# A transformer decoder layer on eight cores: plain fp32 products and tiled self-attention in place of split ones, with a new order on every engine

### What does this kernel compute?

```python
x = x + attn(layernorm(x), Wq, Wk, Wv, Wo)        # 32 query heads, 8 key heads of 16, rope, causal, 128 rows
x = x + xattn(layernorm(x), ctx, Wq, Wk, Wv, Wo)  # 32 query heads, 8 key heads of 128; keys: 128 rows of ctx, 128 of x
x = x + einsum("bsi,oi->bso", layernorm(x), dequantise4(weight_q4, weight_scale)) + bias

# inside xattn, with kv = concatenate([context, latents])
q, k, v = rms_norm(latents @ Wq), rms_norm(kv @ Wk), kv @ Wv      # Wq 512 x 4096, Wk and Wv 512 x 1024
out = (softmax(q k^T / sqrt(128)) v) @ Wo                          # Wo 4096 x 512
```

### What does the change do?

All eight chunks of cross-attention keys and values are made with one plain fp32 matmul for each chunk of 128 input rows, from unsplit weights in four buffers. Of the four head rows of Wo of each j, two stay split and two are multiplied plainly. Self-attention's scores go in four row tiles of 32 rows, its values in four column tiles of 32, both in plain fp32; the masks' matmuls come ahead of the scores. VectorE scales the queries by their RMS before they are transposed, so the bias product and ScalarE's raw copy are gone. Wo has three raw buffers, and every engine's order of work is written out step by step.

```diff
-MADE = ((0, 0), (0, 1), (1, 0), (1, 1), (0, 2), (1, 2), (0, 3), (1, 3))
-MULTIPLIED = {2: 4, 3: 5, 4: 6, 5: 7}
-ENDED = {0: 3, **MULTIPLIED}
+MADE = ((0, 0), (0, 1), (0, 2), (0, 3), (1, 0), (1, 1), (1, 2), (1, 3))
+BUFFERS = {"wq": 2, "wo": 3}
+SLOTS = {"wq": 4, "wo": 2}
+PLAIN = {"wq": ((),) * XKVH, "wo": ((2, 3),) * XKVH}
...
-        ctxT = split("ctxT", [P, C, S])
+        ctxT = sb("ctxT", [P, C, S])
         stats, moments, rstd = sb("stats", [P, 3, 6]), sb("moments", [P, 3, 2]), sb("rstd", [P, 3])
-        raw_wkv = [sb(f"raw_wkv{i}", [P, 2, C, 2 * XD]) for i in range(2)]
-        wkv = [split(f"wkv{i}", [P, 2, C, 2 * XD]) for i in range(2)]
-        raw = {k: [sb(f"raw_{k}{i}", [P, 4, D]) for i in range(2)] for k in ("wq", "wo")}
-        parts = {k: [split(f"{k}{i}", [P, 4, D]) for i in range(2)] for k in ("wq", "wo")}
+        wkv = [sb(f"wkv{i}", [P, 2, C, 2 * XD]) for i in range(PAIRS)]
+        raw = {k: [sb(f"raw_{k}{i}", [P, 4, D]) for i in range(BUFFERS[k])] for k in ("wq", "wo")}
+        parts = {k: [split(f"{k}{i}", [P, SLOTS[k], D]) for i in range(2)] for k in ("wq", "wo")}
...
+        a_v, a_kb, a_qT = sb("a_v", [P, KVH, 2 * HD]), sb("a_kb", [P, 2, S]), sb("a_qT", [P, G, S])
+        a_pT = [raw["wo"][0][:].rearrange("p c (h s) -> p c h s", s=S),
+                raw["wo"][2][:].rearrange("p c (h s) -> p c h s", s=S) if BUFFERS["wo"] == 3 else sb("a_pT1", [P, 4, 4, S])[:]]
...
+            def load_weights(kind, j):
+                i, before = j % BUFFERS[kind], j - BUFFERS[kind]
+                if (kind, j) == ("wq", 1):
+                    sp.wait_ge(aq_ps, 2)
+                if (kind, j) == ("wo", 0):
+                    sp.wait_ge(apv_ps, 1)
...
+                if before >= 0:
+                    for c, done in enumerate(lo_ok[kind]):
+                        if is_split(kind, before, c):
+                            sp.wait_ge(done, splits(kind, before, c))
+                    if PLAIN[kind][before]:
+                        sp.wait_ge(q_ps if kind == "wq" else y_ps, before + 1 if kind == "wq" else 2 * (before + 1))
+                sp.dma_start(raw[kind][i][:].rearrange("p c n -> p (c n)"), io["x_" + kind][j]).then_inc(raw_in[kind][i], 16)
...
+            load_x()
+            load_self_keys_values()
+            load_self_queries(0)
+            load_self_queries(1)
+            load_tables()
+            load_weights("wq", 0)
+            load_keys_values(0)
+            load_context()
+            load_self_output()
+            load_weights("wq", 1)
+            load_keys_values(1)
+            load_keys_values(2)
+            load_keys_values(3)
+            load_weights("wo", 0)
+            load_weights("wo", 2)
+            load_weights("wq", 2)
+            load_weights("wo", 1)
+            load_weights("wq", 3)
+            load_weights("wq", 4)
+            load_last_weights()
...
+            load_bias()
...
+            def keys_blocked():
+                dve.wait_ge(akT_ps, 1)
+                dve.wait_ge(parity_ok, 1)
+                dve.tensor_tensor(a_kb[:], ps_t[:, 0:S].unsqueeze(1).broadcast_to([P, 2, S]),
+                                  parity[:].unsqueeze(2).broadcast_to([P, 2, S]), ALU.mult).then_inc(akb_ok, 1)
...
+            def queries_scaled(j):
+                dve.wait_ge(q_rms_ok, j + 1)
+                wait(dve, qT_ps, j)
+                dve.tensor_tensor(q_raw[:].rearrange("p (g d) -> p g d", g=XG), ps_q[:].rearrange("p (g d) -> p g d", g=XG),
+                                  q_rms[:].unsqueeze(2).broadcast_to([P, XG, XD]), ALU.mult).then_inc(q_ok, 1)
...
+            def output_full(j):
+                some = full_heads(j)
+                dve.wait_ge(o_ps, j + (2 if j == LAST else 1))
+                if j < LAST and split_heads(j):
+                    dve.wait_ge(o_hi, groups(split_heads, j))
+                wait(dve, y_ps, 2 * j)
+                source = ps_q[:, 0:2 * S] if j == LAST else ps_o[:, some[0] * S:]
+                dve.tensor_copy(oT_full[:, some[0]:, :].rearrange("p g s -> p (g s)"), source).then_inc(o_full, 1)
...
+            def masked(n):
+                pe.wait_ge(consts, 3)
+                wait(pe, aexp_ok, n - 3)
+                if n == 2:
+                    pe.wait_ge(akb_ok, 1)
+                    pe.wait_ge(axT_act, 1)
+                if n == 3:
+                    pe.wait_ge(rotated_q, 1)
+                pe.matmul(a_ps_s[n % 4][:], ident16[:], mask[:].rearrange("p t s -> p (t s)"), start=True, stop=False)
...
+            def scores(b, g):
+                pe.wait_ge(aqT_ok, b + 1)
+                pe.wait_ge(akb_ok, 1)
+                for r in range(4):
+                    rows = slice(32 * r, 32 * (r + 1))
+                    mm = pe.matmul(a_ps_s[r][:, 2 * g * S:2 * (g + 1) * S], a_qT[rows, 2 * b + g, :],
+                                   a_kb[rows].rearrange("p i s -> p (i s)"), start=False, stop=g == 1)
+                    if g == 1:
+                        mm.then_inc(as_ps, 1)
...
+            def values(b):
+                for done in apT_ok:
+                    pe.wait_ge(done, 2 * b + 2)
+                pe.wait_ge(av_ok, 1)
+                for i in range(2):
+                    for r in range(4):
+                        mm = pe.matmul(ps_o[32 * r:32 * (r + 1), 2 * b * S:2 * (b + 1) * S], a_v[:, 2 * r + i, :],
+                                       a_pT[b][:, r].rearrange("p (g i) s -> p g i s", i=2)[:, :, i, :], start=i == 0, stop=i == 1)
...
+                rows = xnT if t else ctxT
+                mm = pe.matmul(kv_bank(n)[:].rearrange("p (h w) -> p h w", h=2), rows[:, c, :], wkv[i][:, :, c, :],
+                               start=c == 0, stop=c == C - 1)
...
+            def project_output(j, g):
+                if j == 0 and g == 0:
+                    pe.wait_ge(x_ok, 1)
+                if is_split("wo", j, g):
+                    pe.wait_ge(o_lo, groups(split_heads, j))
+                    pe.wait_ge(lo_ok["wo"][g], splits("wo", j, g))
+                    weight = parts["wo"][j % 2]
                     mm = split_matmuls(pe, ps_y[:], [(oT[0][:, g, :], oT[1][:, g, :], weight[0][:, g, :], weight[1][:, g, :])],
+                                       start=j == 0 and g == 0, stop=j == LAST and g == XG - 1)
+                else:
+                    pe.wait_ge(o_full, groups(full_heads, j))
+                    weights_in(pe, "wo", j)
+                    mm = pe.matmul(ps_y[:], oT_full[:, g, :], raw["wo"][j % BUFFERS["wo"]][:, g, :],
+                                   start=j == 0 and g == 0, stop=j == LAST and g == XG - 1)
...
+            warm_up()
+            masked(0)
+            masked(1)
+            self_rows_transposed()
+            self_keys_values()
+            self_queries(0)
+            self_keys_transposed()
+            self_queries(1)
+            self_queries_transposed(0)
+            masked(2)
+            masked(3)
+            scores(0, 0)
+            scores(0, 1)
+            keys_values(0, 0)
+            keys_values(0, 1)
+            keys_values(0, 2)
+            masked(4)
+            masked(5)
+            self_queries_transposed(1)
+            keys_values(0, 3)
+            masked(6)
+            masked(7)
+            probs_transposed(0)
+            probs_transposed(1)
+            scores(1, 0)
+            probs_transposed(2)
+            probs_transposed(3)
+            scores(1, 1)
+            keys_transposed(0)
+            values(0)
+            keys_values(1, 0)
+            keys_values(1, 1)
+            probs_transposed(4)
+            probs_transposed(5)
+            keys_values(1, 2)
+            probs_transposed(6)
+            probs_transposed(7)
+            keys_values(1, 3)
+            values(1)
+            keys_values(2, 0)
...
+            keys_transposed(2)
+            cross_rows_transposed()
+            keys_values(3, 3)
...
+            cross_scores(5, 0)
+            cross_scores(5, 1)
+            project_output(3, 0)
+            project_output(3, 1)
+            cross_values(4, (0, 1, 2, 3))
+            project_output(3, 2)
+            project_output(3, 3)
+            cross_probs_transposed(5, 0)
+            cross_probs_transposed(5, 1)
+            queries(7, 0)
+            queries_transposed(6)
+            keys_transposed(7)
+            project_output(4, 0)
+            queries(7, 1)
+            queries(7, 2)
+            queries(7, 3)
...
```

More of the change, by code:

```diff
@@ L204, in made, with is_split, splits, groups @@
             return MADE.index((rows, pair)) + 1
+        def is_split(kind, j, c):
+            return c not in PLAIN[kind][j]
+        def splits(kind, j, c):
+            return sum(is_split(kind, i, c) for i in range(j + 1))
+        def groups(some, j):
+            return sum(bool(some(i)) for i in range(j + 1))
+        def split_heads(j):
+            return [g for g in range(XG) if is_split("wo", j, g)]
+        def full_heads(j):
+            return [g for g in range(XG) if not is_split("wo", j, g)]
```

(356 more changed lines are left out.)

1080 lines of the change are left out of this document (509 added, 571 removed).

### What did one profiled run look like?

How to read it: one execution, slowest core, us unless ns; L and a number is a source line. 1 busy time by engine, 2 the same in 40 slices (tenths; PEclk the granted TensorE clock), 3 DMA queues, 4 the chain that set the end, 5 groups by cost and what they waited for, 6 DMA issues and landing times.

```text
span 177.9 us, 2653 instructions; the slowest of 8 cores (173.3 to 177.9 us)
## 1 busy us (share of the span) xinstructions
PE 153.2 (86%) x765; PEld 120.7 (68%) x765; DVE 134.9 (76%) x253; ACT 107.8 (61%) x357; POOL 114.2 (64%) x116
## 2 busy tenths in 40 slices
PE   6794999789989975949999999999983996959984
PEld 6563668675766854738887886887863785828762
DVE  0448696861558478998998998998999999694344
ACT  2005599912377589597499499499228965662200
POOL 1817488860547789866319909909973999998040
PEclk9998799999999999988999999999998799996999
DMA  6898940067994920680299156067060008100001
GB/s 126 203 317 265 352 162 2 2 236 204 265 309 179 368 94 0 199 274 4 29 299 329 55 192 282 0 184 287 4 236 0 0 0 255 42 2 4 0 0 59
DMA packets 5822, 25.89 MB, mean 146 GB/s; under 512 B 1072, under 2 KB 2352, under 8 KB 3120
## 3 DMA queue, kind: packets, MB, share of 16 engines
q1 hardware_dynamic: 5808, 25.73, 44.7%
HBM read 25.46 MB, written 0.26 MB: 145 GB/s over the span
## 4 chain that ended last, share of the span: by engine, by line
DVE 25%; PE 18%; issue 15%; ACT 15%; POOL 13%; DMA 12%; ACTq 0%; DVEq 0%; POOLq 0%; SPq 0%
DMA raw_wq<-in_x_wq 10%; PE ps_y L51 7%; DVE neg_max L653 4%; ACT p L457 4%; ACT wq_hi L481 4%; DVE wq_lo L217 4%; DVE p L664 3%; POOL p L357 3%; DVE qT_lo L647 2%; ACT q_squares L443 2%; POOL wkv_lo L232 2%; DVE pT_lo L669 2%; PE ps_p L917 2%; POOL raw_wo L357 2%; PE ps_s L51 2%
## 5 line engine op out<-in xcount | busy, mean ns | idle before, releaser
L217 POOL TENSOR_TENSOR wo_lo<-raw_wo,wo_hi 128x512 fp32r<-128x512 f32 x32 | 48.6, 1539 | 2.6 <-DVE wo_hi L210 2.6
L457 ACT ACTIVATE p<-ps_s,bias,q_rms 128x256 f32<-128x256 f32 x32 | 17.8, 564 | 18.7 <-DVE bias L657 18.7
L217 DVE TENSOR_TENSOR wq_lo<-raw_wq,wq_hi 128x512 fp32r<-128x512 f32 x26 | 20.8, 825 | 2.0 <-ACT wq_hi L481 1.5
L481 ACT ACTIVATE wq_hi<-raw_wq 128x512 fp32r<-128x512 f32 x32 | 20.0, 661 | 2.6 <-DMA raw_wq<-in_x_wq 2.6
L917 PE MATMUL ps_p<-ident,p 128*128 128x128 f32 x60 | 10.2, 297 | 12.5 <-DVE p L664 10.4
L917 PEld LDWEIGHTS ps_p<-ident,p 128*128 128x128 f32 x60 | 6.9, 146 | 16.4 <-DVE p L664 14.3
L305 POOL TENSOR_TENSOR k_rms<-k_mean,rms_eps 128x2 f32<-128x2 f32 x8 | 3.3, 417 | 22.8 <-ACT k_squares L422 22.8
L664 DVE TENSOR_TENSOR p<-p,inv 128x512 f32<-128x512 f32 x16 | 15.9, 991 | 0.6
L51 PE MATMUL ps_y<-wo_hi,oT_hi 128*128 128x512 f32 x32 | 15.5, 485 | 0.2 <-DVE oT_lo L675 0.2
L51 PE MATMUL ps_y<-wo_lo,oT_hi 128*128 128x512 f32 x32 | 14.1, 439 | 0.0
L51 PE MATMUL ps_y<-wo_hi,oT_lo 128*128 128x512 f32 x32 | 14.0, 438 | 0.0
(11 more groups left out here) (253 smaller groups left out, 474.0 us busy)
## 6 DMA issues: line engine op xcount, KB each, us to landing
raw_wq<-in_x_wq SPq DMA_DIRECT2D x8, 1024.0 KB, 8.3
raw_wo<-in_x_wo SPq DMA_DIRECT2D x8, 1024.0 KB, 6.1
raw_wkv<-in_x_wkv SPq DMA_DIRECT2D x4, 1024.0 KB, 8.9
raw_wq<-in_a_wq SPq DMA_DIRECT2D x2, 512.0 KB, 8.8
raw_wo<-in_a_wo SPq DMA_DIRECT2D x1, 1024.0 KB, 15.3
raw_wo<-in_a_wkv SPq DMA_DIRECT2D x1, 512.0 KB, 6.0
raw_wkv<-in_q SPq DMA_DIRECT2D x1, 512.0 KB, 7.6
raw_wkv<-in_q_scale SPq DMA_DIRECT2D x1, 512.0 KB, 8.7
```

The source lines that it names most:

```text
L217: eng.tensor_tensor(parts[kind][j % 2][1][:, c, :], raw[kind][j % 2][:, c, :], f32(parts[kind][j % 2][0][:, c, :]), ALU.subtract).then_inc ...
L457: e = act.activation(p[:, g, :], ps_s[h][:, g % 2 * KV:(g % 2 + 1) * KV], ACT.Exp, bias=bias[:, g:g + 1], scale=q_rms[:, j % 2, g:g + 1], ...
L481: weights_high(act, lambda out, src: act.activation(out, src, ACT.Copy), kind, j, c)
```

### How fast was the old version?

| what | before |
|---|---|
| time, median of 3 (range) | 178.54 us (178.19 to 178.56) |
| profiled execution: span of the slowest core | 177.9 us |
| spans of the 8 cores | 173.3 to 177.9 us |
| mean granted TensorE clock of the dies | 0.961 and 0.961 |
| busy: PE, DVE, ACT, POOL | 153.2, 134.9, 107.8, 114.2 us |
| the three terms of the Wo products, 32 matmuls each | 15.5, 14.1 and 14.0 us |
| the masks' matmuls of self-attention, 8 in all | 0.39 to 0.45 us each |
| low parts of Wo on POOL (32) | 48.6 us |
| high parts of the queries' weights on ACT (32) | 20.0 us |
| bias from maximum and RMS on DVE (16) | 8.9 us |
| products with four chunks of 256 columns, plain fp32 (L57) | 2.0 us for four |
| DMA | 25.7 MB, 44.7% of the queues' time |

### What happened to the run time?

The kernel now needs 8.0% less time.

The kernel takes 163.9 us after the change (median; 163.3 to 164.9) against 178.5 us before. The ratio is 0.920, with a 95% interval from 0.915 to 0.925. The gain is 14.6 us; the time forecast was 156 us.

What follows compares the result with a forecast made beforehand. TensorE was taken to bound the kernel, VectorE close behind. TensorE's work falling from 153 to about 126 us, with the same 25 us idle, gave 151 us; 5 us for mutual waits and loads made 156 us, range 148 to 166.

Steps and rivals of the forecast that it cites:

- the plain product is 0.93 us, a key-value product of one chunk was 1.21 us: TensorE's cross-attention keys and values: four plain matmuls replace three-matmul chunk products; thirty-two save 9 us, sixteen plain Wo products 7 us.
- Self-attention on TensorE: Values of 8.5 us and scores of about 11 us become 32 tiled matmuls of 4 to 16 us, saving 3 to 15 us.
- PE falls to about 126 us: TensorE's total work falls from 153 us to about 126 through plain products and tiled self-attention.
- With the same idle time: TensorE's 25 us of idle time stays, giving 151 us; 5 us more for mutual waits and early key loads.
- VectorE falls to about 122 us: VectorE falls from 135 us, losing low parts (10.6 us) and bias products (8.9 us), gaining query scaling (about 8 us).
- The way to a slower kernel: Written-out orders and early loads make engines wait throughout, the clock falls after gaps: 181 us; slower given 0.04.

### Why was the prediction right or wrong?

The forecast was 156 us in a range from 148 to 166 us; 163.9 us was measured, against 178.5 us before. The direction and the range held, but two terms of the sum were wrong by 22 and 15 us in opposite directions. That they cancelled in large part is luck.

**The main cause of the gain is that VectorE, ScalarE and GpSimd have less to do.** Of the 14.7 us between the profiled spans, 10.0 are idle time of TensorE that is gone, and 12.4 us had been waits for probabilities that VectorE scales or splits; after the change these are 0.3 us. With splitting work put back until VectorE had 133.9 us (134.9 before, 107.5 after), the new order and the tiled self-attention kept, the kernel took 186.8 us (one execution), more than the 177.6 to 179.0 us of the kernel before on the same chip. So at that load the new order, as it is written, brings nothing. In the old order, plain keys and values alone took 11.2 us of work from VectorE and 13.9 us from GpSimd and added 3.1 us to TensorE's; TensorE's idle time fell by 6.0 us, and the kernel took 177.0 us, 0.985 [0.974, 0.996] of the time before. What the new order adds once the load is light was not tried.

The three engines were not relieved one by one either, but the trace of the kernel before shows one way from GpSimd to TensorE. A scaling of the probabilities on VectorE takes 0.69 us there when GpSimd is idle. Four of TensorE's five waits for a scaling, 6.9 of 10.4 us, stand behind one that took 1.31 to 1.57 us, each while GpSimd was at work on a 128x512 tensor (start us, us, engine, line, out<-in; the last row is a scaling with GpSimd idle):

```profile
76.16 3.06 POOL L217 TENSOR_TENSOR wo_lo<-raw_wo,wo_hi 128x512 fp32r<-128x512 f32 x2 [1.23 <-DVE wo_hi L210]
...
76.52 1.56 DVE L664 TENSOR_TENSOR p<-p,inv 128x512 f32<-128x512 f32 x1
...
78.14 0.97 PE L917 MATMUL ps_p<-ident,p 128*128 128x128 f32 x4 [2.40 <-DVE p L664]
...
90.01 0.69 DVE L664 TENSOR_TENSOR p<-p,inv 128x512 f32<-128x512 f32 x1
```

**The first step that failed: "the plain product is 0.93 us, a key-value product of one chunk was 1.21 us".** I took busy times of groups of interleaved, pipelined matmuls and added them. Three groups that take turns each count the overlap of their neighbours. From one start to the next, the product of three rounded matmuls is 0.70 us (three times 0.233 us) and the plain one 0.86 us. So the 48 plain products did not save 16 us; by starts they cost 48 x 0.16 = 7.7 us, and in the runs somewhat less. With three rounded matmuls put in the place of each, and no splitting work with them, the kernel took 158.3 us. TensorE was busy 5.6 us less, compared on cores at full clock, which is 0.12 us for each product. In the old order 32 plain products added 0.10 us each. The rest of the way to 0.16 us was not traced. The Trainium skill's "FP8 and Floating Point Precision", under "TensorE Precision Notes", has true fp32 in 4 passes through the array. By that a plain product would, as an estimate, take four times as long as one rounded matmul, and the trace has 0.86 us against 0.233 us, 3.7 times.

**Self-attention on TensorE** was forecast to fall by 15 us if the four tiles run at once, and by 3 us if one after another. They run at once: four row-tiled matmuls of 256 columns take 0.43 us together, half of the 0.86 us of one full plain matmul of 512 columns. But the old cost had been overcounted in the same way: by starts, four value products took 0.91 us, and the 32 of them are now two groups of eight tiled matmuls in 1.0 us each, 7.3 to 2.0 us in all; 24 score matmuls of 0.233 us, 5.6 us, became four groups of 0.43, 1.7 us. That is 9 us. The Trainium skill's "TensorEngine Tiling (Array Packing)", under "Key Properties", says that tiles operate independently, and the trace agrees.

**"PE falls to about 126 us"** therefore came out as 148.5 us. (The terms add up to 122 us with the tiles at once and to 134 us one after another; 126 lies between, and the forecast gives no reason for it.) The two terms as measured, 5 to 6 us more and 9 us less, give 3 to 4 us less, and the page has 4.7 us less.

**"With the same idle time"** was the second wrong term, the other way: 25 us and 5 more were forecast, 14.7 us were left. I had counted the relief of VectorE and then let none of it reach TensorE's waits, though 12.4 us of the idle time stood against VectorE. So 126 + 30 became 148.5 + 14.7, the span of 163.2 us.

**"VectorE falls to about 122 us"** was 14 us too high. Part of it is that its operations on two SBUF tensors became shorter: the scaling of the probabilities, not touched by the change, went from 991 to 748 ns in the mean (16 of them, 3.9 us), the low parts of the queries' weights from 825 to 707 ns. The scaling of the queries, forecast at 8 us, took 5.5.

**The way to a slower kernel**, in which engines wait for each other and for DMA throughout and the clock falls after the gaps, did not come about: TensorE's idle time fell by 10.0 us, and the mean granted clock of the slowest core is 0.96 before and after.

**What the sum left out: the clock.** Since its mean is the same in both kernels, it explains none of the 14.6 us; it is time that the change could have gained besides. After the change TensorE is busy 13.1 of 20 us from 15 to 35 us, with waits of 1.1 and 2.0 us at the end, and from 33.5 to 40.3 us its granted clock is 0.50, the lower level of 1.2 GHz, where the work is almost back to back. With 8 us of extra self-attention products the clock stayed at 1.00 and the time was the same, 163.8 us; with 2.8 us of extra products ahead of the two waits it was 161 us, 0.903 [0.894, 0.912]. So 8 us of TensorE's work in this stage are worth nothing at the end, and the clock takes about 3 us (163.9 against 161). A second low stretch is not explained. From about 50 us the granted clock is 0.81 on all eight cores for 6 to 15 us, on the slowest one behind 9 us in which TensorE was never idle. The traces with added products don't have it, but nothing shows that the gaps from 29 to 34 us brought it about.

### What carries over to other kernels?

Price a matmul by the distance from its start to that of the next one, never by the busy time of a group that takes turns with others, and compare work between runs only at the same granted clock. Where TensorE waits for an engine, taking work from that engine is worth more than TensorE's own: here plain fp32 products cost it 5 to 6 us and the kernel still gained 14.6. Before counting how busy VectorE is, look at which of its operations run beside GpSimd. And when work is taken from a stretch in which TensorE already has gaps, look at the granted clock of the stretch behind it.

### What did the runs show of the hardware that was not expected?

VectorE's time for an operation on two SBUF tensors goes with what GpSimd does at the same moment. In the kernel before, the 16 scalings of 128x512 probabilities on the slowest core average 991 ns, but none of them takes that: the eight with GpSimd idle took 0.69 us each, and the eight beside one of GpSimd's operations on large tensors 0.91 to 1.57 us. After the change 15 took 0.69 us and one, beside a split on GpSimd, 1.59 us, which makes the mean of 748 ns. One of the 15 ran beside GpSimd's work on a 128x4 tensor and was not longer. A reduction from PSUM took 681 and 688 ns in the mean of the two kernels. No run changed GpSimd's work alone. The Trainium skill's "GPSIMD Engine Reference", under "Specifications", says that GpSimd's SBUF interfaces are shared with VectorE and names VectorE's instructions with two SBUF inputs among those that contend; the traces agree.

After the change the granted clock from 35 to 50 us was 0.81 to 0.95 on the eight cores. On the slowest one two plain products held TensorE from 34.16 to 37.74 us, 1.79 us each in place of 0.86, so it ran at the lower level, 1.2 GHz, for a time. With 2.8 us of products added ahead of waits of 1.1 and 2.0 us the clock was 1.00 there, and extra work made the kernel faster.
